# A gather-and-scatter graph layer: one comparison for 14 tiles with its numbers in PSUM, and selectors in three parts

### What does this kernel compute?

```python
hid = silu(edge_scalars @ fc_w1 / sqrt(64))
w1, w2, w3, w4, w5 = split(hid @ fc_w2 / sqrt(64), [64, 128, 160, 192])
es, ev = h_s[edge_src], h_v[edge_src]          # gathered rows
e0, e1 = edge_attr[:, :1], edge_attr[:, 1:4]
m_s1 = w1 * es * e0
m_s2 = w4 * einsum('eci,ei->ec', ev, e1) / 3
m_v1 = (w2 * es)[:, :, None] * e1[:, None, :]
m_v2 = w3[:, :, None] * ev * e0[:, :, None]
m_v3 = w5[:, :, None] * cross(ev, e1[:, None, :]) / 2
agg = segment_sum(concat(...), edge_dst)       # then output matmuls, gates, residual, layer norm
```

### What was edited?

The numbers 0 to 31 are copied once into the last 32 columns of a PSUM bank whose first 448 columns hold edge weights. One comparison makes the one-hot rows of all 14 tiles, after a wait on the edge weights' matmuls into that bank. Selectors are made in three parts: 4 tiles ahead of the first products, 4 behind them, 6 where the second half stood (ahead of the third products in the last pair). TensorE waits for the part that it needs.

```diff
+PARTS = [(0, FIRST[2]), (FIRST[2], HALF), (HALF, SLOTS)]
+SELECTORS = len(PARTS)
...
+    iota_ps = banks[0][:, 512 - WINDOW:512]
...
+            dve.wait_ge(s_const, 2)
+            nc.vector.tensor_copy(iota_ps, iota[:, :]).then_inc(s_iota_ps, 1)
...
-            def point(it, v, half):
-
-                n, hot = hot_of(half)
-                r = rel[:, bass.ds(v * SLOTS + half * HALF, n)].rearrange("p (j n) -> p j n", n=1)\
-                    .to_broadcast([P, n, WINDOW])
-                io = iota[:, :].rearrange("p (j n) -> p j n", j=1).to_broadcast([P, n, WINDOW])
+            def point(it, v):
+
+                hot = onehot.rearrange("p (j n) -> p j n", n=WINDOW)
+                r = rel[:, bass.ds(v * SLOTS, SLOTS)].rearrange("p (j n) -> p j n", n=1)\
+                    .to_broadcast([P, SLOTS, WINDOW])
+                io = iota_ps.rearrange("p (j n) -> p j n", j=1).to_broadcast([P, SLOTS, WINDOW])
 
                 dve.wait_ge(s_rel, it + 1)
+
+                dve.wait_ge(s_w, it * NG + 2)
                 nc.vector.tensor_tensor(hot, io, r, ALU.is_equal).then_inc(s_onehot, 1)
...
-            def select(it, v, half):
+            def select(it, v, part):
 
-                n, hot = hot_of(half)
-                a = half * HALF
-                dve.wait_ge(s_onehot, it * 2 + (half + 1))
+                a, b = PARTS[part]
+                hot = onehot[:, a * WINDOW:b * WINDOW].rearrange("p (j n) -> p j n", n=WINDOW)
+                dve.wait_ge(s_onehot, it + 1)
 
                 dve.wait_ge(s_attr, v * 16 + 16)
 
-                dve.wait_ge(s_agg, it * NG + 4 * (half + 1))
+                dve.wait_ge(s_agg, it * NG + (2, 4, 8)[part])
...
-                    point(it, v, 0)
+                    point(it, v)
                     select(it, v, 0)
                     multiply(it, 0, last_pair)
-                    point(it, v, 1)
+                    select(it, v, 1)
                     multiply(it, 1, last_pair)
                     add_sums(it, 0, at_node(0))
-                    multiply(it, 2, last_pair)
-                    move_window(v, 0, j)
-                    select(it, v, 1)
-                    multiply(it, 3, last_pair)
+                    if last_pair:
+                        move_window(v, 0, j)
+                        select(it, v, 2)
+                        multiply(it, 2, last_pair)
+                    else:
+                        multiply(it, 2, last_pair)
+                        move_window(v, 0, j)
+                        select(it, v, 2)
+                        multiply(it, 3, last_pair)
                     add_sums(it, 1, at_node(1))
...
+            pe.wait_ge(s_iota_ps, 1)
...
-                if g % 4 == 0:
-                    pe.wait_ge(s_sel, it * 2 + (1 + g // 4))
+                if g in (0, 2, 4):
+                    pe.wait_ge(s_sel, it * SELECTORS + (1 + g // 2))
```

More of the change, by code:

```diff
@@ L231, in build @@
     sums_ps = banks[4:6]
+    iota_ps = banks[0][:, 512 - WINDOW:512]
+    assert 2 * W_COLS <= 512 - WINDOW
     turned_ps = banks[6]
@@ L282, in build @@
     s_zeroed = sem("accumulators_zeroed")
+    s_iota_ps = sem("window_numbers_in_psum")
     s_sums_zero = sem("unit_sums_zeroed")
@@ L730, in multiply @@
                 last.then_inc(s_prod, groups_done(g, last_pair))
-            def hot_of(half):
-                n = (HALF, SLOTS - HALF)[half]
-                return n, onehot[:, half * HALF * WINDOW:(half * HALF + n) * WINDOW].rearrange("p (j n) -> p j n", n=WINDOW)
-            def point(it, v, half):
-                n, hot = hot_of(half)
-                r = rel[:, bass.ds(v * SLOTS + half * HALF, n)].rearrange("p (j n) -> p j n", n=1)\
-                    .to_broadcast([P, n, WINDOW])
-                io = iota[:, :].rearrange("p (j n) -> p j n", j=1).to_broadcast([P, n, WINDOW])
+            def point(it, v):
[3 more added lines that the diff above has]
+                io = iota_ps.rearrange("p (j n) -> p j n", j=1).to_broadcast([P, SLOTS, WINDOW])
@@ L752, in select @@
                 dve.wait_ge(s_attr, v * 16 + 16)
-                dve.wait_ge(s_agg, it * NG + 4 * (half + 1))
-                e = attr[:, bass.ds((v * SLOTS + a) * COMP, n * COMP)].rearrange("p (j k n) -> p j k n", k=COMP, n=1)\
-                    .to_broadcast([P, n, COMP, WINDOW])
+                dve.wait_ge(s_agg, it * NG + (2, 4, 8)[part])
+                e = attr[:, bass.ds((v * SLOTS + a) * COMP, (b - a) * COMP)].rearrange("p (j k n) -> p j k n", k=COMP, n=1)\
+                    .to_broadcast([P, b - a, COMP, WINDOW])
@@ L757, in select @@
                 nc.vector.tensor_tensor(
-                    selector[:, a * P:(a + n) * P].rearrange("p (j k n) -> p j k n", k=COMP, n=WINDOW),
-                    hot.rearrange("p j (k n) -> p j k n", k=1).to_broadcast([P, n, COMP, WINDOW]), e, ALU.mult)\
+                    selector[:, a * P:b * P].rearrange("p (j k n) -> p j k n", k=COMP, n=WINDOW),
+                    hot.rearrange("p j (k n) -> p j k n", k=1).to_broadcast([P, b - a, COMP, WINDOW]), e, ALU.mult)\
                     .then_inc(s_sel, 1)
```

### What does the profiler show before the change?

The page is one execution under the profiler, slowest core; times in us unless marked ns, Lnnn a source line. Parts: engine busy times, 40 slices in busy tenths (PEclk is TensorE's granted clock), DMA queues, the critical chain, the costliest instruction groups (busy, mean ns, idle before and its releaser), DMA issues.

```text
span 1064.8 us, 37284 instructions
## 1 busy us (share of the span) xinstructions
PE 915.9 (86%) x10546; PEld 606.1 (57%) x10546; DVE 772.8 (73%) x2330; ACT 421.9 (40%) x1209; POOL 782.2 (73%) x826
## 2 busy tenths in 40 slices
PE   7898889889888898889888888898888888898886
PEld 6465555555555565556555555565556555565554
DVE  7677777777777777777777777777777777777764
ACT  6334343434343434343434334343434343434342
POOL 5777777777777777777777777777777777777770
PEclk9899999999999999989999999999999999999996
DMA  8334343434343434343434343434444443434340
GB/s 264 92 98 114 98 113 98 113 98 116 98 114 98 113 99 114 100 112 99 112 101 113 100 115 98 113 103 114 104 107 110 103 111 102 110 101 112 102 112 21
DMA packets 128644, 114.81 MB, mean 108 GB/s; under 512 B 60626, under 2 KB 107164, under 8 KB 128636
## 3 DMA queue, kind: packets, MB, share of 16 engines
q0 software_dynamic: 38688, 66.08, 23.6%
q1 hardware_dynamic: 61212, 32.35, 11.8%
q10 hardware_dynamic: 28736, 16.28, 5.3%
HBM read 107.71 MB, written 6.92 MB: 108 GB/s over the span
## 4 chain that ended last, share of the span: by engine, by line
POOL 40%; issue 38%; DMA 9%; DVE 5%; POOLq 4%; PE 2%; DVEq 1%; ACT 1%; SPq 0%; ACTq 0%
POOL arena L445 40%; DMA arena<-h_table,index 6%; DVE arena L727 3%; POOLq L308 2%; DMA index<-src_dram 1%; DVE arena L718 1%; POOLq L453 1%; POOLq L441 1%; DMA acc_k<-xb_dram 1%; PE bank L954 0%; PE bank L956 0%; DMA edges<-edges_dram 0%; POOLq L433 0%; DMA h_table<-arena 0%; PE bank L967 0%
## 5 line engine op out<-in xcount | busy, mean ns | idle before, releaser
L445 POOL DMA_INDIRECT arena<-h_table,index x806 | 769.4, 955 | 255.5 <-issue 235.8
L1006 PE MATMUL bank<-arena,selector 128*32 128x192 f32 (+2 forms) x6448 | 362.9, 332 | 80.0 <-DVE arena L727 79.9
L727 DVE TENSOR_TENSOR arena<-bank,arena 128x288 f32<-128x288 f32 x806 | 332.4, 448 | 0.0
L1006 PEld LDWEIGHTS bank<-arena,selector 128*32 128x32 f32 x6448 | 235.9, 110 | 142.4 <-DVE arena L727 107.5
L718 DVE TENSOR_TENSOR arena<-bank,arena 128x256 f32<-128x256 f32 x461 | 179.6, 390 | 172.9 <-DMA arena<-h_table,index 163.7
L980 PE MATMUL bank<-weights,hidden 64*128 64x224 f32 x1620 | 227.4, 392 | 0.0
L980 PEld LDWEIGHTS bank<-weights,hidden 64*128 64x128 f32 x1620 | 143.3, 194 | 117.2 <-issue 112.9
L967 PE MATMUL bank<-edges,weights 128*128 128x512 f32 x236 | 131.6, 642 | 33.6 <-DMA edges<-edges_dram 31.6
L500 ACT ACTIVATE hidden<-bank 128x512 f32<-128x512 f32 x118 | 64.2, 544 | 228.5 <-PE bank L967 104.3
L757 DVE TENSOR_TENSOR selector<-arena,attr 128x1024 f32<-128x1024 f32 x116 | 126.7, 1092 | 25.2 <-PE bank L1006 9.7
L1042 PE MATMUL bank<-weights,acc_t 128*128 128x96 f32 (+3 forms) x696 | 103.1, 299 | 0.0
(11 more groups left out here) (105 smaller groups left out, 490.2 us busy)
## 6 DMA issues: line engine op xcount, KB each, us to landing
edges<-edges_dram SPq DMA_DIRECT2D x59, 256.0 KB, 2.7
arena<-h_table,index POOLq DMA_INDIRECT x806, 2.5
edges<-edges_dram SPq DMA_DIRECT2D x59, 192.0 KB
rows_in<-rows_dram ACTq DMA_DIRECT2D x58, 80.5 KB
out_dram<-normed ACTq DMA_DIRECT2D x58, 80.0 KB
xa_t<-xa_dram ACTq DMA_DIRECT2D x58, 64.0 KB
index<-src_dram SPq DMA_DIRECT2D x177, 2.0 KB
attr<-attr_dram SPq DMA_DIRECT2D x60, 28.0 KB
```

What stands on the lines that cost most here:

```text
L445: pool.indirect_dma_start(out=gathered[:, j, :], out_offset=None, in_=table, in_offset=bass.IndirectOffsetOnAxis(ap=index[g // 2][:, col:c ...
L727: last = nc.vector.tensor_tensor(bass.AP(arena, products_at + (2 * g + k) * PROD, [[ARENA, P], [KIND_STEP, 3], [V_CH, 3], [1, V_CH]]), kin ...
L1006: last = nc.tensor.matmul(sums_ps[ab][c * WINDOW:(c + 1) * WINDOW, to:to + count * length], selector[:, j * P + c * WINDOW:j * P + (c + 1) ...
```

### How long did it take before?

| what | value |
|---|---|
| median of 3 runs | 1064.86 us (1062.12 to 1067.24) |
| profiled execution, its time and its span | 1066.65 us, 1064.8 us |
| TensorE, VectorE, GpSimd, ScalarE busy | 86%, 73%, 73%, 40% |
| mean granted TensorE clock, share of full speed | 0.969 |
| first gather starts, last gather ends | 24.05 us, 1038.66 us |
| VectorE waits for gathered rows | 163.7 us in 183 waits |
| GpSimd's idle time before gathers, put down to "issue" | 235.8 us in 774 gaps, 0.3 us the longest |
| GpSimd's idle time before gathers, put down to VectorE's products | 6.1 us in 20 gaps, 0.3 us the longest |

### What did the forecast say?

GpSimd's gathers bound the kernel: some 1,012 us with their gaps, 24.05 us of projections ahead, 26.1 us of tail behind, of 1,064.8. With a net from 5 us gained to some lost, it expected 1,064 us, range 1,057 to 1,072.

### Did it help?

The kernel needs nearly the same time, 0.34% more.

| kernel | median | runs |
|---|---|---|
| before, same session | 1065.42 us (1062.12 to 1068.27) | 20 |
| changed | 1069.54 us (1066.21 to 1071.29) | 20 |

The ratio is 1.0034, 95% interval 1.0022 to 1.0047: the change costs 2.3 to 5.0 us. The profiled execution took 1069.36 us and its span is 1067.6, against 1064.8. Its first gather starts at 24.73 us (24.05 before), its last one ends at 1042.09 us (1038.66), and the part behind that is 25.5 us (26.1).

What follows compares the result with a forecast made beforehand.

Steps and rivals of the forecast that it cites:

- the gathers set the time: GpSimd's 806 gathers, 955 ns each and about 0.30 us apart, take some 1,012 of 1,064.8 us; VectorE's loop work is hidden.
- the mechanism: Gathers starting under a VectorE instruction with both operands in SBUF take 1.03 us, beside products from PSUM 0.95; ceiling about 9 us.
- the new hold: Second selector part, both operands in SBUF, replaces the comparison over the same gather's start, past it by 0.24 instead of 0.21 us.
- the net: Whole kernel, holds removed against the hold added: from 5 us gained to some us lost.
- Its own gather: The gather starting at 506.93 while a comparison with both operands in SBUF runs until 507.14; it takes 1.03 us.
- The term saved at the first selectors: The first selector part ends early enough to spare another gather; no separate size given.
- the strongest way to slower: Wait before the comparison starts VectorE 0.2 us later; second part holds its gather 0.2 us longer in 58 iterations: 1,076 us.

### Why was the prediction wrong?

The prediction gave 1,064 us with 1,057 to 1,072, and 63% to no change. The kernel became 0.34% slower (interval 0.22 to 0.47%), inside the half per cent that was called no change and inside the range, but on the other side of the time before.

**Right: the gathers set the time.** GpSimd's gathers of rows follow one another 0.30 us apart, and most of VectorE's work hides behind them. VectorE's comparisons and selectors take the same sum, 171.7 us, before and after. From the first gather's start to the last one's end the trace grew by 2.7 us, and so did the gathers' busy time (769.4 to 772.1). The first gather also starts 0.7 us later and the part behind the last one is 0.6 us shorter; these two nearly cancel, and the span grew by 2.8. Of the 3.6 us by the ratio, the gathers explain most; the rest lies within the interval (2.3 to 5.0).

**Right: the mechanism.** The prediction said that a gather which starts under a VectorE instruction with both operands in SBUF is stretched, and beside one that reads PSUM is not. The traces agree. A gather takes longer by about what is left of such an instruction less 0.13 us (left 0.20, longer by 0.074; 0.28, 0.15; 0.45, 0.32). With the second selector part at the same place but reading one operand from PSUM, the gather took 0.95 us. The gather of 0.95 us that the prediction put beside products, at 508.26, in fact starts just behind them, beside an addition that reads PSUM. The reading holds all the same: 148 gathers of the trace before start under products alone, and they take 0.945 us in the mean and 0.962 at most.

In the Trainium skill, the page "SBUF — State Buffer", section "SBUF: two separate sides", says that VectorE and GpSimd share a pair of ports under an exclusive lock, and that a VectorE operation with two SBUF inputs takes it against a GpSimd operation that reads SBUF; whoever starts first keeps it for the whole instruction. The holds here and the run with a PSUM operand agree. The last clause was not seen in the other direction, as two lines of the trace before show, GpSimd and then VectorE:

```profile
504.43 0.94 POOL L445 DMA_INDIRECT arena<-h_table,index  x1 [0.30 <-issue]
504.58 1.22 DVE L757 TENSOR_TENSOR selector<-arena,attr 128x1024 f32<-128x1024 f32 x1 [0.32 <-DVE arena L744]
```

In that trace 56 first selectors began 0.1 to 0.3 us into such a gather; they took 1,226 ns in the mean, as all of them do, and the gathers 945. In these pairs only what runs at a gather's start matters.

**Wrong: the size of the new hold, and so the net.** The prediction set the end of the second selector part 0.24 us past the gather's start, against 0.21 for the comparison that it replaces. It called the net a range from 5 us gained to some lost and gave 1,064 us, about one below the time before. It did not turn the overlap into a duration. Its own gather (0.21 us covered, 1.03 us long, against 0.95) gives by the rule above some 0.11 us at 0.24, an estimate: 6.4 us in 58 iterations, more than the comparison's. Measured, 0.28 in place of 0.20 us doubled the hold: 8.4 us in 56 gathers in place of 4.1. Since the first 0.13 us are free, a small difference of overlaps is a large one of holds. The term saved at the first selectors was 1.1 us, as only 19 gathers had paid there. Against the 4.3 lost that leaves about 3 us, near the 2.7 by which the gathers' busy time grew.

**Wrong: the wait, put at nothing in the sum.** The prediction named a later VectorE, 0.2 us by the additional wait for the edge weights, only as the strongest way to slower, with 1,076 us. It happens, with about half that size, in nearly every iteration: the gap ahead of the comparison grew from 1.09 to 1.19 us in the median. In the kernel before, that wait alone gave a ratio of 1.0035, as much as the whole change, through other gathers. With only the numbers moved to PSUM, the comparison no longer held the sixth gather of an iteration, but the wait that this needs pushed the first selectors, made for eight tiles at once, over the fifth; together the ratio was 1.0009. Without the wait the second part would hold its gather by only some 0.05 us, and the change might have gained; this is an estimate (0.28 less 0.1 less 0.13), and it was not tried.

**The main cause.** The second selector part, two SBUF operands and 0.69 us long, lies over the start of one gather in 56 of 58 iterations and holds it 0.15 us, on the engine that sets the time: 8.4 us, where the comparison there had cost 4.1. With the part moved behind the second products and the sums, and everything else of the change kept, this hold is gone and the kernel took 0.9938 of the time before; with one operand of the part in PSUM it took 0.9940.

**Open.** These two runs are some 10 us below the changed kernel by their ratios, more than the 8.4 us of the hold. Their gathers' busy times are only 4.9 and 3.5 us below it (767.2 and 768.6 against 772.1), as the last selector part now holds another gather, by 4.0 and 4.8 us in all. Against the kernel before they are 6 us shorter by their medians, and their gathers only 2.2 and 0.8 us less busy (769.4 before). Another share is in the part behind the last gather: it is 26.1 us in the trace before, 25.5 in that of the changed kernel, 23.6 and 21.4 in these two, and 21.0 with the numbers in PSUM alone. Each kernel has one trace, and the kernel before has none from the session of these two. So how much of the 6 us comes from that part, and whether the move of the selectors has to do with it, is not shown.

### What carries over to other kernels?

When one engine runs back to back, look for its single long instructions, and at what the other engines did at their start; an average of 958 in place of 955 ns hides one in fourteen that takes 1.10 us. An instruction that is free by its engine's share may still have to be placed: between two starts, in an idle stretch, or with an operand in another memory. A wait that is already met is not free either, if what comes after it slides over such a start; so price a change of order by the new overlaps, one by one, in each iteration.

### What did the runs show of the hardware that was not expected?

TensorE's granted clock in the tail differs between executions of like kernels. In stretches of the changed kernel and then of the one with only the numbers moved to PSUM (busy us and count of TensorE, its weight loads, VectorE, ScalarE and GpSimd, then granted clock, DMA share, GB/s):

```profile
1036.00:1040.00 4.00, 2.09 (x30) 1.28 (x28) 3.38 (x9) 3.40 (x11) 3.09 (x4) 0.96 0.60 163
1040.00:1044.00 4.00, 4.00 (x7) 1.69 (x7) 1.15 (x3) 0.60 (x1) 1.79 (x2) 0.50 0.37 96
1044.00:1048.00 4.00, 4.00 (x37) 2.62 (x36) 2.35 (x9) 0.94 (x2) 0.00 (x0) 0.50 0.06 17
```

```profile
1036.00:1040.00 4.00, 1.94 (x29) 1.24 (x29) 2.31 (x9) 3.17 (x11) 3.09 (x4) 1.00 0.57 170
1040.00:1044.00 4.00, 4.00 (x31) 2.48 (x35) 2.44 (x6) 0.60 (x1) 1.60 (x2) 0.71 0.36 86
1044.00:1048.00 4.00, 4.00 (x32) 2.84 (x24) 3.30 (x14) 1.43 (x3) 0.00 (x0) 0.86 0.16 38
```

In both, TensorE was busy for only half of the first stretch and waited at its end 1.91 and 1.69 us for a load of edges; then the clock was at 0.50 (1.2 of 2.4 GHz) for eight microseconds in one and at 0.71 and 0.86 in the mean in the other. The first pair of matmuls behind that wait took 2.07 and 1.12 us in the chains that ended last, and the part behind the last gather 25.5 and 21.0 us. Medians of few runs of this kernel may carry some of that.
